# First-FFN results scattered to token rows in place of gathered slots, on one Trainium2 core

## The chip, the cores and the metric

The kernel runs on one core of one Trainium2 chip. The metric is device time in microseconds; the times below are of three runs of the kernel before. Profiles show one execution under the hardware profiler. Engines are named as in the profile: PE (TensorE), DVE (VectorE), ACT (ScalarE), POOL (GpSimd), SP (SyncE, which here only issues transfers).

## What is computed

Two pre-norm blocks on 4096 tokens (16 x 256) of width 128, each an attention and a mixture-of-experts FFN with a residual:

```python
x = x + _L0_attn_ref(_layernorm(x), ...)   # gated linear attention
x = x + _L0_ffn_ref(_layernorm(x), ...)    # 64 experts, top 3, 64 places each
x = x + _L1_attn_ref(_layernorm(x), ...)   # latent attention, 16 heads, causal
x = x + _L1_ffn_ref(_layernorm(x), ...)    # 8 experts, top 2
```

The change is around the first FFN. A token's three choices get a place in their expert in token order; choices beyond place 63 are dropped and count zero:

```python
pos = (jnp.cumsum(oh, axis=0) * oh).sum(-1) - 1
valid = pos < C
buf = jnp.zeros((E, C, D), x.dtype).at[fe, pos].set(xf[tok], mode='drop')
...
rows = y[fe, jnp.minimum(pos, C - 1)] * (fg * valid.astype(x.dtype))[:, None]
out = jnp.zeros_like(xf).at[tok].add(rows)
```

## The kernel before

The tokens are cut into 8 groups of 512 (4 tiles of 128). The program has four stages, one after the other, and each engine has its own program for each stage, written as steps over the groups with lags between the engines.

*Attention 0 and router* (about 0 to 208 us). Besides the attention, the router picks three experts per token and gives each choice a place (`pos0`). Per group PE makes 24 small products (`tabulate`, L1726 ff.) that write token numbers into a table of 64 expert places by 32 expert pairs, DVE adds them to `table` (L1164), and L1188 turns the table into `sid`, the token of each slot. SP stores the normalised tokens to `xf_rows` (L462), one transfer per group. Before these, SP queues the first eight pairs' weights and 17 MB of zeros for the second FFN's rows (L459).

*First FFN* (about 208 to 306 us). 64 experts are taken as 32 pairs. For each pair, POOL gathers 128 token rows into one of four buffers `xs` (L617, waiting on SP's stores of all tokens and on PE's transposition four pairs earlier); PE transposes them (L1770), multiplies by w1 (L1777) and, after a gelu on ACT (L832) and a copy and an addition on DVE, by w2 (L1795); DVE adds the bias into one of four buffers `ys` (L1212); SP stores the 128 result rows to `slots_out` in slot order (L452) and then loads the weights eight pairs ahead (L447, L448, two transfers of 512 KB).

*Transition* (about 306 to 366 us). When all stores have landed, SP loads constants (L473, L476), DVE makes masks and the gates (to L1259, which multiplies the gates by `valid`), and ACT and PE fold weights (`wf`, L1262, L841 to L846). `slots()` (L1153 ff.), on DVE within the FFN loop, has turned each choice into a slot number `gslot`. POOL gathers three rows per token by `gslot` into `R`, 12 gathers of 128 rows per group (L636), and DVE adds them to `X` times the gates (L1275 for group 0, L1291 later), then the norm statistics (L1001 to L1013), POOL's power (L574), ACT's scaling (L853) and PE (L1840) start attention 1.

*Attention 1* (about 330 to 753 us). Eight steps of eight head pairs. In each step POOL has, in an order written by hand, the 12 gathers of a later group's results (two per pair in pairs 0 to 5, paced by ACT's exponentials), 16 causal masks (L673), and 8 scatters of an earlier group's routed rows for the second FFN (L653). SP has the key fills (L493, L494) and stores of parts (L482).

*Second FFN* (about 753 to 911 us). SP loads tiles of 128 routed rows (L515) once the scatters of the groups up to 5 have landed (`s_scat1`, L527), PE transposes them (L2021) and so on; POOL scatters the results (L704).

The gathers and masks of attention 1 on POOL are laid out by these lines:

```python
if i < 6:
    slots_of += [paced(4 * i), gathered(next(g_next)), masked(i, 0), scattered(next(s_next)), masked(i, 1), gathered(next(g_next))]
else:
    slots_of += [masked(i, 0), masked(i, 1)]
if i in (4, 5):
    slots_of.append(scattered(next(s_next)))
```

Of the kernel before, what the change touches and what calls it, by code (L numbers as in the profile page):

```python
# [25 lines left out]
ALU = mybir.AluOpType  # L26
# [12 lines left out]
GT = 4  # L39
# [44 lines left out]
NPLACE = NTOK * K1  # L84
PAIRS = RING // 2
# [65 lines left out]
def build(nc, x, first_w, first_b, w1, b1t, w2, b2, second_w, W1t, W2t, out, const, masks, rope):  # L151
    with ExitStack() as ctx:
# [7 lines left out]
        xf_rows = nc.dram_tensor("xf_rows", [NTOK, P], F32).ap()  # L160
        slots_out = nc.dram_tensor("slots_out", [NSLOT0, P], F32).ap()
# [33 lines left out]
        gslot = sb("gslot", [P, NT, K0], U32)  # L195
        valid = sb("valid", [P, NT, K0])
        pos0 = sb("pos0", [P, NT, K0])
        ix0 = sb("ix0", [P, NT, K0], BF16)
        first_slot = sb("first_slot", [P, NT, K0])
# [3 lines left out]
        table = sb("table", [P, NPAIR])  # L203
        sid = sb("sid", [P, NPAIR], U32)
        rs0 = sb("rs0", [P, NT])
# [39 lines left out]
        ohp = eb("ohp", [P, GT, K0, E0])  # L245

# [105 lines left out]
        s_put = [sem("s_put0"), sem("s_put1")]  # L352
# [10 lines left out]
        s_gat = [sem("s_gat0"), sem("s_gat1")]  # L363
        s_radd, s_gslot = sem("s_radd"), sem("s_gslot")
# [8 lines left out]
        s_fill, fill_from = [[sem(f"s_fill{i}") for i in range(RD)], s_yo], [0, 16 * (NPAIR // NQ)]  # L373
# [3 lines left out]
        s_tok, tok_end = s_gat + s_put, 16 * (NPAIR // NQ)  # L377
        s_put = s_put + s_gat
        put_from = [tok_end] * 2 + [tok_end + 16 * K0 * 2 + 16 * GT * K0 * (NG // 2 - 1 + p) for p in range(2)]
# [12 lines left out]
        s_zero1 = sem("s_zero1")  # L392
# [34 lines left out]

        def blocks(ap2, m):

            return ap2.rearrange("p (c two m) -> p c two m", two=2, m=m)  # L430
# [3 lines left out]
        def _(sp):  # L434
# [23 lines left out]
            for a in range(8):  # L458
                sp.dma_start(z1[4 * a:4 * a + 4].rearrange("a p n -> p a n"), zrow[:].unsqueeze(1).broadcast_to([P, 4, 8 * PX])).then_inc(s_zero1, 16)  # L459
            for g in range(NG):  # L460
                sp.wait_ge(s_xf, g + 1)
                sp.dma_start(xf_rows[g * GN:(g + 1) * GN, :].rearrange("(t p) d -> p t d", p=P), xf[:, g % 2]).then_inc(s_xfst[g % 2], 16)  # L462
# [63 lines left out]
            sp.wait_ge(s_zero1, 16 * 8)  # L526
# [18 lines left out]
            for q in range(NQ1):  # L545
                sp.wait_ge(s_put[q], put_from[q] + 16 * len(range(q, ND1, NQ1)))
# [11 lines left out]
        def _(pool):  # L558
# [54 lines left out]
            for pair in range(NPAIR):  # L613
                q = pair % NQ
                if pair >= NQ:
# [4 lines left out]
                    bounds_check=NTOK - 1, oob_is_err=False).then_inc(s_tok[q], 16)  # L620


            pool.wait_ge(s_gslot, 1)
            for q in range(NQ):
                pool.wait_ge(s_yo[q], 16 * (NPAIR // NQ))

            def is_first(g):
                return isinstance(g, int) and g == 0

            def gather_rows(grp, t, k):  # L630
                if t == 0 and k == 0:
                    if at_second(grp.g):
                        scale_shift(3, Group(0, 0, 0))
                    if after(grp.g, 2):
                        pool.wait_ge(s_radd, grp.g - 1)
# [1498 lines left out]
```

## Time and profile before

| | us |
|---|---|
| median of 3 runs | 869.48 |
| lowest, highest | 865.39, 870.73 |
| span of the profiled execution | 934.2 |

The profiled execution is 64.7 us (7.4%) longer than the median; only its span is given, so this stands for its time. Times inside the trace are counted from the span's start. A row of an order of time has its start, its duration, the engine and the line; "[4.14 <-DMA ...]" is the idle time of that engine just before and what ended it. A row with "xN" joins N instructions. In the chain of waits, each row is what the next one waited for.

### The profile page before, as it was taken

To read this page: it belongs to the slowest core of one execution; us is meant where nothing else is said; L and a number is where in the kernel's file an instruction comes from. 1 tells how busy PE (TensorE), PEld (TensorE's weight loads), DVE (VectorE), ACT (ScalarE), POOL (GpSimd) and SP (SyncE) were. 2 spreads that over 40 slices of the span, in tenths; PEclk is the share of its full clock that TensorE was granted. 3 is DMA by queue.
4 is the path that set the end of the run, shared out by engine and by line. 5 is a ranking of instruction groups with operands and counts; after the bars stand their busy time and mean duration, and the time that the engine had idled before them with its cause. 6 is when DMAs were issued, how large, how long until landed. Compare 5 with 4: busy or idle time off the path is not lost.

```text
span 934.2 us, 19818 instructions
## 1 busy us (share of the span) xinstructions
PE 749.0 (80%) x6004; PEld 508.0 (54%) x6004; DVE 622.9 (67%) x2777; ACT 411.4 (44%) x989; POOL 421.6 (45%) x603
## 2 busy tenths in 40 slices
PE   6888888779999163778887978889898868889980
PEld 3556666534556022556666656666676645446650
DVE  4479999665666334777886877778787736535546
ACT  3366665431222240454554544455554434334444
POOL 2254554325330564534465564634242435555550
PEclk9799999799999585799998998979899989999995
DMA  9999000004997241277745564545455112222218
GB/s 204 371 406 357 13 13 24 13 12 162 402 405 288 67 140 34 81 199 245 200 131 163 149 179 135 150 132 158 141 162 141 42 41 57 66 66 78 71 51 269
DMA packets 83752, 140.57 MB, mean 150 GB/s; under 512 B 11042, under 2 KB 42792, under 8 KB 83398
## 3 DMA queue, kind: packets, MB, share of 16 engines
q1 hardware_dynamic: 74086, 121.96, 40.6%
q0 software_dynamic: 8416, 16.86, 6.3%
q8 instruction: 51, 0.84, 0.4%
q10 hardware_dynamic: 1152, 0.52, 0.2%
q14 instruction: 47, 0.39, 0.1%
HBM read 72.36 MB, written 44.83 MB: 125 GB/s over the span
## 4 chain that ended last, share of the span: by engine, by line
PE 48%; DVE 22%; issue 13%; DMA 5%; ACT 5%; SPq 3%; another core or an unknown queue 2%; POOL 1%; POOLq 0%; DVEq 0%; ACTq 0%
PE banks L1885 6%; PE banks L2025 3%; PE banks L1777 3%; PE bank L1795 3%; PE bank L1645 3%; PE bank L1910 3%; PE bank L1927 3%; DVE sb_scratch L1338 2%; PE bank L2039 2%; PE bank L1911 2%; DMA sb_S<-sb_mT 2%; DVE sb_st L1001 2%; PE bank L1946 1%; DVE sb_scratch L1336 1%
## 5 line engine op out<-in xcount | busy, mean ns | idle before, releaser
L899 ACT ACTIVATE sb_PT<-bank 128x384 f32<-128x384 f32 x256 | 121.4, 491 | 141.6 <-PE bank L1913 67.5
L1885 PE MATMUL banks<-sb_S 120*128 120x256 f32 x512 | 125.3, 329 | 29.6 <-DVE sb_mx L1338 16.0
L636 POOL DMA_INDIRECT sb_R<-slots_out,sb_gslot x96 | 98.7, 1028 | 87.4 <-ACT sb_PT L899 42.3
L1336 DVE CUSTOM_DVE_ANT_0 sb_scratch<-banks,sb_maskq 128x128 bf16<-128x128 f32 x256 | 74.0, 289 | 84.7 <-PE banks L1885 55.7
L1910 PE MATMUL bank<-sb_S 122*128 122x256 f32 x256 | 102.7, 401 | 13.2 <-DMA sb_S<-sb_mT 6.6
L1885 PEld LDWEIGHTS banks<-sb_S 120*128 120x128 f32 x512 | 85.6, 208 | 49.7 <-issue 33.4
L1338 DVE CUSTOM_DVE_ANT_0 sb_scratch<-banks,sb_maskq 128x256 bf16<-128x256 f32 x256 | 107.5, 420 | 0.0
L673 POOL TENSOR_SCALAR_AFFINE_SELECT sb_PT<-sb_PT 128x256 f32<-128x256 f32 x128 | 52.7, 414 | 110.6 <-ACT sb_PT L899 107.8
L704 POOL DMA_INDIRECT rows_out<-sb_yd,sb_dest x71 | 69.1, 973 | 58.2 <-DVE sb_dest L1541 38.2
L2025 PE MATMUL banks<-sb_w1d,sb_xdT 128*128 x142 | 76.5, 621 | 1.7 <-issue 1.4
L1911 PE MATMUL bank<-sb_S 122*128 122x256 f32 x256 | 75.6, 295 | 0.0
L653 POOL DMA_INDIRECT rows_in<-sb_xg,sb_srow x64 | 63.8, 997 | 22.2 <-issue 19.3
L1910 PEld LDWEIGHTS bank<-sb_S 122*128 122x128 f32 x256 | 52.3, 204 | 27.2 <-issue 15.4
L1533 DVE TENSOR_TENSOR sb_ac<-banks,sb_sg 128x256 f32<-128x256 f32 x71 | 30.1, 424 | 47.4 <-ACT sb_sg L942 33.9
L942 ACT ACTIVATE sb_sg<-banks 128x256 f32<-128x256 f32 x71 | 27.4, 385 | 70.0 <-PE banks L2025 55.6
L1911 PEld LDWEIGHTS bank<-sb_S 122*128 122x128 f32 x256 | 52.9, 207 | 7.3 <-issue 7.3
L832 ACT ACTIVATE sb_gT<-sb_hT 128x512 f32<-128x512 f32 x32 | 20.2, 630 | 78.8 <-DVE sb_hT L1202 66.9
L617 POOL DMA_INDIRECT sb_xs<-xf_rows,sb_sid x32 | 32.2, 1007 | 47.5 <-PE banks L1770 20.9
L2039 PEld LDWEIGHTS bank<-sb_w2d,sb_acT 128*128 128x128 f32 x284 | 37.9, 193 | 16.3 <-issue 14.9
L2039 PE MATMUL bank<-sb_w2d,sb_acT 128*128 x284 | 45.6, 284 | 0.0
L1645 PE MATMUL bank<-sb_Q,sb_K 128*64 128x64 f32 x768 | 36.1, 242 | 11.0 <-DVE sb_K L1076 7.1
L574 POOL TENSOR_TENSOR sb_rs<-sb_ve,sb_mhalf 128x4 f32<-128x4 f32 x32 | 33.3, 1040 | 25.7 <-DVE sb_ve L1013 25.7
(325 smaller groups left out, 1764.8 us busy)
## 6 DMA issues: line engine op xcount, KB each, us to landing
sb_S<-sb_RR SPq DMA_DIRECT2D x56, 384.0 KB
rows_in<-sb_zrow SPq DMA_DIRECT2D x8, 2080.0 KB, 24.9
sb_w1r<-w SPq DMA_DIRECT2D x32, 512.0 KB
sb_w2r<-w SPq DMA_DIRECT2D x32, 512.0 KB
sb_S<-parts SPq DMA_DIRECT2D x128, 96.0 KB
parts<-sb_qkh SPq DMA_DIRECT2D x32, 256.0 KB
sb_xd<-rows_in SPq DMA_DIRECT2D x71, 65.0 KB
parts<-sb_qkl SPq DMA_DIRECT2D x16, 256.0 KB
```

The lines of the kernel that those rows point to most:

```text
L636: pool.indirect_dma_start(out=R[:, grp.par, t * K0 + k, :], out_offset=None, in_=slots_out[:, :], in_offset=bass.IndirectOffsetOnAxis(ap=g ...
L653: pool.indirect_dma_start(out=rows1_in[:, :], out_offset=bass.IndirectOffsetOnAxis(ap=srow1[:, p, t, k:k + 1], axis=0), in_=xg[:, p, t, :] ...
L704: pool.indirect_dma_start(out=rows1_out[:, :], out_offset=bass.IndirectOffsetOnAxis(ap=dest[:, t:t + 1], axis=0), in_=yd[:, t % NQ1, :], i ...
L899: act.activation(PT[:, i % 2, n, :], bank[4 + n % 2][:, P:512], ACT.Exp, scale=SCORE_SCALE).then_inc(s_exp, 1)
L1336: dve.tensor_tensor_reduce(spare[:, 0:P], own[:, P:2 * P], maskq[:, 0], 1.0, MASKED, ALU.add, ALU.max, accum_out=m[:, n // GB, n % GB, 0:1])
L1338: dve.tensor_tensor_reduce(spare[:, P:], own[:, 2 * P:], maskq[:].rearrange("p a b -> p (a b)"), 1.0, MASKED, ALU.add, ALU.max, accum_out= ...
L1645: last = pe.matmul(bank[6 - lv % 2 if lv else 1][h * HB:(h + 1) * HB, t * HB:(t + 1) * HB], K[:, p, mine], Q[:, p, mine], start=True, stop ...
L1885: last = pe.matmul(bank[b][:, c * 2 * P:(c + 1) * 2 * P], SQ[0:KM, 2 * r + h, n0:n0 + P], keys, start=(c == 0), stop=(c == 1), skip_group_ ...
L1910: pe.matmul(bk[:, 0:2 * P], k1, q, start=True, stop=False, skip_group_check=True)
L1911: last = pe.matmul(bk[:, 2 * P:4 * P], k0, q, start=False, stop=(n < BY_POOL), skip_group_check=True)
L2025: pe.matmul(bank[1 + p][:], xdT[:, p], w1d[:, bass.ds(e, 1), :].rearrange("p o n -> p (o n)"), start=True, stop=True).then_inc(s_h, 1)
L2039: last = pe.matmul(bank[6 + p][:, 0:P], acT[:, p, c * P:(c + 1) * P], w2d[:, bass.ds(e, 1), c, :].rearrange("p o n -> p (o n)"), start=(c ...
```

## The change

1. `slots_out`, the 32 stores of slots, `slots()` with `gslot` and `valid`, and the 96 gathers by `gslot` are gone. POOL scatters the 128 results of each pair straight to `rows0_out`, a row per token and choice, by `place0` (new L650); the groups' `R` are then loaded with plain transfers by SP (new L482), two halves for group 0 and one transfer of 768 KB for each later group.
2. Places never written must be zero (dropped choices): SP clears `rows0_out` in 8 transfers of 768 KB (new L462) from a block of zeros that DVE sets at its start (new L991). `xf_rows` gets one row of zeros in its middle for slots without a token; token numbers from 2048 on move by one (`token_row`).
3. POOL's order in the first FFN: the first eight pairs' token gathers, then for each pair its scatter and the token gather eight pairs ahead.
4. The table keeps the three choices apart (128 x 96; PE's 24 products per group write three column ranges, t inside k). DVE reduces it over the choices ahead of `sid`, and after `sid` five small operations make `place0`. Slots without a token get a place out of bounds.
5. ACT's fill of two columns of `V1` (L845, L846) moves ahead of the copies of `wkvdT` and `wf`.
6. POOL in attention 1: no gathers and no pacing; both masks, then one scatter, in each of the eight pairs.

```diff
-            def store(pair, q):
-                sp.wait_ge(s_ys, pair + 1)
-                sp.dma_start(slots_out[bass.ds(pair * P, P), :], ys[:, q, :]).then_inc(s_yo[q], 16)
...
+            def clear_results(g):
+                first = token_row(g) * K0
+                sp.dma_start(rows0_out[first:first + GN * K0, :].rearrange("(p a b) d -> p a (b d)", p=P, a=K0),
+                             zblock[:].unsqueeze(1).broadcast_to([P, K0, GT * P])).then_inc(s_zero, 16)
...
-            for pair in range(NPAIR):
-                store(pair, pair % NQ)
-                if pair + PAIRS < NPAIR:
-                    weights(pair + PAIRS, pair % PAIRS)
+            for pair in range(NPAIR - PAIRS):
+                sp.wait_ge(s_ys, pair + 1)
+                weights(pair + PAIRS, pair % PAIRS)
             for q in range(NQ):
                 sp.wait_ge(s_yo[q], 16 * (NPAIR // NQ))
+
+            def results_in(g, t0, t1, signal):
+                first = (token_row(g) + t0 * P) * K0
+                sp.dma_start(R[:, g % 2, t0 * K0:t1 * K0].rearrange("p (t k) d -> p t (k d)", k=K0),
+                             rows0_out[first:first + (t1 - t0) * P * K0, :].rearrange("(t p k) d -> p t (k d)", p=P, k=K0)).then_inc(signal, 16)
+
+            results_in(0, 0, GT // 2, s_gat[0])
+            results_in(0, GT // 2, GT, s_gat[1])
...
+            def group_results(grp):
+                if grp.g > 0:
+                    if grp.g > 1:
+                        sp.wait_ge(s_radd, grp.g - 1)
+                    results_in(grp.g, 0, GT, s_gat[grp.par])
+
             slots_of = []
             for i in range(ND):
+                if i == 1:
+                    slots_of.append((group_results, 0))
...
+            def results_of(pair):
+                q = pair % NQ
+                pool.wait_ge(s_ys, pair + 1)
                 pool.indirect_dma_start(
-                    out=R[:, grp.par, t * K0 + k, :], out_offset=None, in_=slots_out[:, :],
-                    in_offset=bass.IndirectOffsetOnAxis(ap=gslot[:, grp.g * GT + t, k:k + 1], axis=0),
-                    bounds_check=NSLOT0 - 1, oob_is_err=False).then_inc(s_gat[t // 2 if is_first(grp.g) else grp.par], 16)
+                    out=rows0_out[:, :], out_offset=bass.IndirectOffsetOnAxis(ap=place0[:, pair:pair + 1], axis=0),
+                    in_=ys[:, q, :], in_offset=None, bounds_check=(NTOK + 1) * K0 - 1, oob_is_err=False).then_inc(s_yo[q], 16)
+
+            pool.wait_ge(s_zero, zero_end)
+            for pair in range(2 * NQ):
+                tokens_of(pair)
+            pool.wait_ge(s_sid, 2)
+            for pair in range(NPAIR):
+                results_of(pair)
+                if pair + 2 * NQ < NPAIR:
+                    tokens_of(pair + 2 * NQ)
...
-                if i < 6:
-                    slots_of += [paced(4 * i), gathered(next(g_next)), masked(i, 0), scattered(next(s_next)), masked(i, 1), gathered(next(g_next))]
-                else:
-                    slots_of += [masked(i, 0), masked(i, 1)]
-                if i in (4, 5):
-                    slots_of.append(scattered(next(s_next)))
+                slots_of += [masked(i, 0), masked(i, 1), scattered(i)]
...
             dve.wait_ge(s_tadd, NG)
-            dve.tensor_scalar(sid[:], table[:], float(NTOK // 2), None, ALU.add).then_inc(s_sid, 1)
+            link(dve.tensor_reduce(named[:, 0], table[:].rearrange("p k n -> p n k"), AX.X, ALU.add))
+            dve.tensor_scalar(sid[:], named[:, 0], float(NTOK // 2), None, ALU.add).then_inc(s_sid, 1)
```

POOL around the first FFN. Before, the token gathers (`sb_xs`) run on alone to the gathers of results:

```order
L617 DMA sb_xs<-xf_rows,sb_sid 128x128 [waits s_xfst0,s_xfst1,s_sid,s_count]
L617 DMA sb_xs<-xf_rows,sb_sid 128x128 x3
L617 DMA sb_xs<-xf_rows,sb_sid 128x128 [waits s_xsTp] x28
L636 DMA sb_R<-slots_out,sb_gslot 128x128 [waits s_yo2,s_yo3,s_yo1,s_zero1,s_yo0,s_gslot]
L636 DMA sb_R<-slots_out,sb_gslot 128x128 x11
L574 TENSOR_TENSOR sb_rs<-sb_ve,sb_mhalf 128x4 [waits s_ve3]
```

After, scatters of results (`rows_out<-sb_ys`) stand between them:

```order
L642 DMA sb_xs<-xf_rows,sb_sid 128x128 [waits s_xfst1,s_xfst0,s_zero,s_sid,s_count]
L642 DMA sb_xs<-xf_rows,sb_sid 128x128 x3
L642 DMA sb_xs<-xf_rows,sb_sid 128x128 [waits s_xsTp] x4
L650 DMA rows_out<-sb_ys,sb_place 12291x128 [waits s_ys,s_sid]
L642 DMA sb_xs<-xf_rows,sb_sid 128x128 [waits s_xsTp]
L650 DMA rows_out<-sb_ys,sb_place 12291x128 [waits s_ys]
```

The pair of rows L642, L650 goes on for 24 pairs, then eight scatters follow. The token gather of pair 8 waited for a transposition only and now stands behind the scatter of pair 0, which waits for that pair's result.

SP after the last weights of the first FFN. Before, the last stores and then the constants:

```order
L452 DMA slots_out<-sb_ys 128x128 [waits s_ys] x8
L473 DMA sb_wc<-second_w 128x904 [waits s_yo2,s_yo3,s_yo1,s_yo0]
L473 DMA sb_rope<-rope 128x256
L476 DMA sb_S<-sb_onerow 1x8x512 [waits s_pre]
L476 DMA sb_S<-sb_onerow 1x8x512
```

After, the loads of results (`sb_R<-rows_out`), of group 0 in halves, then of groups 1 and 2:

```order
L482 DMA sb_R<-rows_out 128x2x384 [waits s_yo2,s_yo3,s_yo1,s_yo0]
L482 DMA sb_R<-rows_out 128x2x384
L490 DMA sb_wc<-second_w 128x904
L490 DMA sb_rope<-rope 128x256
L493 DMA sb_S<-sb_onerow 1x8x512 [waits s_pre]
L493 DMA sb_S<-sb_onerow 1x8x512
L482 DMA sb_R<-rows_out 128x4x384
L482 DMA sb_R<-rows_out 128x4x384 [waits s_radd]
```

The same semaphores (`s_yo`) now wait for POOL's scatters, and the constants stand behind the two halves.

POOL in a full step of attention 1, the end of its eight pairs (`sb_PT` masks, `rows_in` scatters of routed rows). Before:

```order
L636 DMA sb_R<-slots_out,sb_gslot 128x128 [waits s_exp]
L673 AFFINE_SELECT sb_PT<-sb_PT 128x256 [waits s_exp]
L653 DMA rows_in<-sb_xg,sb_srow 32768x130
L673 AFFINE_SELECT sb_PT<-sb_PT 128x256 [waits s_exp]
L636 DMA sb_R<-slots_out,sb_gslot 128x128
L653 DMA rows_in<-sb_xg,sb_srow 32768x130
L673 AFFINE_SELECT sb_PT<-sb_PT 128x256 [waits s_exp] x2
L574 TENSOR_TENSOR sb_rs<-sb_ve,sb_mhalf 128x4 [waits s_ve3]
L576 TENSOR_TENSOR sb_nb<-sb_nm,sb_rs 128x4 [waits s_rs3]
L673 AFFINE_SELECT sb_PT<-sb_PT 128x256 [waits s_exp] x2
```

After:

```order
L674 DMA rows_in<-sb_xg,sb_srow 32768x130
L688 AFFINE_SELECT sb_PT<-sb_PT 128x256 [waits s_exp] x2
L674 DMA rows_in<-sb_xg,sb_srow 32768x130
L599 TENSOR_TENSOR sb_rs<-sb_ve,sb_mhalf 128x4 [waits s_ve3]
L601 TENSOR_TENSOR sb_nb<-sb_nm,sb_rs 128x4 [waits s_rs3]
L688 AFFINE_SELECT sb_PT<-sb_PT 128x256 [waits s_exp] x2
L674 DMA rows_in<-sb_xg,sb_srow 32768x130
```

The last scatter of a step stood in its sixth pair and now stands behind the masks of its eighth.

## Rows read from the trace of the kernel before

**Rows 1.** The page: span, busy time of each engine, and POOL's gathers of results.

```profile
span 934.2 us, 19818 instructions
...
PE 749.0 (80%) x6004; PEld 508.0 (54%) x6004; DVE 622.9 (67%) x2777; ACT 411.4 (44%) x989; POOL 421.6 (45%) x603
...
L636 POOL DMA_INDIRECT sb_R<-slots_out,sb_gslot x96 | 98.7, 1028 | 87.4 <-ACT sb_PT L899 42.3
```

**Rows 2.** The chain of waits, end of the first FFN: start us, us, what.

```profile
305.34 0.30 DVE sb_ys L1212
305.66 1.53 DMA slots_out<-sb_ys
...
314.67 2.51 DMA sb_R<-slots_out,sb_gslot
```

**Rows 3.** Order of time on DVE, ScalarE and SP in the transition.

```profile
312.87 0.20 DVE L1262 COPY sb_wf<-sb_wc 128x64 f32<-128x64 f32 x1 [1.70 <-DMA sb_S<-sb_onerow]
317.21 2.33 DVE L1275 SCALAR_TENSOR_TENSOR sb_X<-sb_R,sb_gates,sb_X 128x128 f32<-128x128 f32 x6 [4.14 <-DMA sb_R<-slots_out,sb_gslot]
325.20 2.29 DVE L1275 SCALAR_TENSOR_TENSOR sb_X<-sb_R,sb_gates,sb_X 128x128 f32<-128x128 f32 x6 [5.67 <-DMA sb_R<-slots_out,sb_gslot]
...
315.46 2.65 ACT L845 ACTIVATE sb_V<-sb_cst 128x2944 f32<-128x2944 f32 x1
...
309.23 1.54 SPq L476 DMA_DIRECT2D sb_S<-sb_onerow  x2
```

**Rows 4.** Windows: us, busy us of each engine (x), clock, DMA share, GB/s.

```profile
95.00:200.00 105.00, 89.26 (x972) 61.49 (x973) 87.50 (x310) 58.71 (x138) 47.99 (x97) 0.95 0.05 17
208.00:224.00 16.00, 15.46 (x95) 6.94 (x92) 6.17 (x15) 1.26 (x2) 10.27 (x10) 1.00 0.16 42
224.00:300.00 76.00, 76.00 (x665) 42.56 (x665) 50.64 (x112) 17.58 (x28) 21.96 (x22) 1.00 0.98 376
```

**Rows 5.** Order of time, DVE L1212 (pairs 0, 3), PE L1770 (pairs 8, 11).

```profile
223.18 0.29 DVE L1212 TENSOR_TENSOR sb_ys<-bank,sb_b_b 128x128 f32<-128x128 f32 x1 [2.05 <-remote]
...
229.42 0.29 DVE L1212 TENSOR_TENSOR sb_ys<-bank,sb_b_b 128x128 f32<-128x128 f32 x1 [0.40 <-issue]
...
228.02 0.33 PE L1770 MATMUL banks<-sb_cst,sb_xs 128*128 128x128 f32 x1
...
236.66 0.33 PE L1770 MATMUL bank<-sb_cst,sb_xs 128*128 128x128 f32 x1
```

**Rows 6.** Waits of DVE, 330:366 and 753:911 (us, times, longest); window 330:366.

```profile
DVE sb_scratch L1336 <- remote: 16.6, 3, 10.2
...
DVE sb_acT L1537 <- remote: 9.9, 4, 3.5
...
330.00:366.00 36.00, 15.16 (x58) 7.44 (x56) 8.58 (x25) 9.70 (x15) 24.92 (x26) 0.74 0.39 110
```

**Rows 7.** The chain of waits, start of the first FFN.

```profile
207.56 0.19 DVE sb_sid L1188
...
208.70 2.65 DMA sb_xs<-xf_rows,sb_sid
```

**Rows 8.** The chain of waits while w1d (2 MB) is loaded.

```profile
409.49 6.12 DMA sb_S<-sb_mT
```

**Rows 9.** End of attention 1: order of time, POOL and SP; chain.

```profile
740.30 1.04 POOL L653 DMA_INDIRECT rows_in<-sb_xg,sb_srow  x1 [0.17 <-issue]
...
750.31 0.41 POOL L673 TENSOR_SCALAR_AFFINE_SELECT sb_PT<-sb_PT 128x256 f32<-128x256 f32 x1 [0.87 <-ACT sb_PT L899]
...
744.30 16.87 SPq L515 DMA_DIRECT2D sb_xd<-rows_in  x5
...
753.80 0.80 PE banks L2021
...
765.15 1.79 DMA sb_xd<-rows_in
```

**Rows 10.** Groups of instructions, POOL, 224:300: busy us, mean ns, idle before.

```profile
L617 POOL DMA_INDIRECT sb_xs<-xf_rows,sb_sid x22 | 22.0, 998 | 40.9 <-PE banks L1770 20.9 <-PE bank L1770 20.0
```

More of the change, by code:

```diff
@@ L84 @@
 NPLACE = NTOK * K1
+NO_ROW = 32768.0
 PAIRS = RING // 2
@@ L202, in build @@
         diag_m = sb("diag_m", [P, HB])
-        table = sb("table", [P, NPAIR])
+        table = sb("table", [P, K0, NPAIR])
+        named = sb("named", [P, 4, NPAIR])
         sid = sb("sid", [P, NPAIR], U32)
+        place0 = sb("place0", [P, NPAIR], U32)
         rs0 = sb("rs0", [P, NT])
@@ L351, in build @@
         s_xfst = [sem("s_xfst0"), sem("s_xfst1")]
-        s_put = [sem("s_put0"), sem("s_put1")]
+        s_put = [sem(f"s_put{i}") for i in range(NQ1)]
         c_F, c_G, c_H, c_W = sem("c_F"), sem("c_G"), sem("c_H"), sem("c_W")
@@ L612, in _, with tokens_of @@
                 pool.wait_ge(s_xfst[p], 16 * (NG // 2))
-            for pair in range(NPAIR):
+            def tokens_of(pair):
                 q = pair % NQ
@@ L661, in routed @@
                 scatter_rows(grp.par, t, k)
-            def paced(n):
-                def stage(grp):
-                    if n or after(grp.g, 1):
-                        pool.wait_ge(s_exp, 4 * ND * grp.g + n)
-                return stage, NOW
             def masked(i, n):
@@ L1163, in tabulate @@
                     dve.wait_ge(s_tadd, g)
-                dve.tensor_tensor(table[:], table[:], router_bank(g)[:, 0:NPAIR], ALU.add).then_inc(s_tadd, 1)
+                dve.tensor_tensor(table[:], table[:], router_bank(g)[:, 0:K0 * NPAIR].rearrange("p (k n) -> p k n", k=K0), ALU.add
+                                  ).then_inc(s_tadd, 1)
             def lev(n):
@@ L1185, in _ @@
             tabulate(last)
+            link = Chain(dve, s_tadd, 0, NG + 5, first=NG)
             dve.wait_ge(s_tadd, NG)
-            dve.tensor_scalar(sid[:], table[:], float(NTOK // 2), None, ALU.add).then_inc(s_sid, 1)
+            link(dve.tensor_reduce(named[:, 0], table[:].rearrange("p k n -> p n k"), AX.X, ALU.add))
+            dve.tensor_scalar(sid[:], named[:, 0], float(NTOK // 2), None, ALU.add).then_inc(s_sid, 1)
+            link(dve.tensor_scalar(named[:, 2:4], table[:, 1:K0], 0.0, None, ALU.not_equal))
+            link(dve.scalar_tensor_tensor(named[:, 2], named[:, 3], 2.0, named[:, 2], ALU.mult, ALU.add))
+            link(dve.tensor_scalar(named[:, 1], named[:, 0], 0.0, NO_ROW, ALU.is_equal, ALU.mult))
+            link(dve.scalar_tensor_tensor(named[:, 2], named[:, 0], float(K0), named[:, 2], ALU.mult, ALU.add))
+            link.end()
+            dve.scalar_tensor_tensor(place0[:], named[:, 2], float(K0 * (NTOK // 2)), named[:, 1], ALU.add, ALU.add).then_inc(s_sid, 1)
             def tokens_in(pair, i):
@@ L1230, in _ @@
                     outputs(pair - 1)
-                if pair == NQ:
-                    slots()
-            link = Chain(dve, c_T, 0, 7)
+            link = Chain(dve, c_T, 0, 6)
             for q in range(NQ):
@@ L1728, in tabulate @@
                 pe.wait_ge(s_lgc, g + 1)
-                for t in range(GT):
-                    for k in range(K0):
+                for k in range(K0):
+                    for t in range(GT):
                         for h in range(2):
-                            last = pe.matmul(router_bank(g)[h * CAP:(h + 1) * CAP, 0:NPAIR], oa[:, t, k], ohid[:, t, k, h::2],
-                                             start=(t == 0 and k == 0), stop=(t == GT - 1 and k == K0 - 1), skip_group_check=True)
+                            last = pe.matmul(router_bank(g)[h * CAP:(h + 1) * CAP, k * NPAIR:(k + 1) * NPAIR], oa[:, t, k], ohid[:, t, k, h::2],
+                                             start=(t == 0), stop=(t == GT - 1), skip_group_check=True)
                 last.then_inc(s_tbl, 1)
```

86 lines of the change are left out of this document (37 added, 49 removed).

## The prediction

> **What bounds the kernel now.** I read the page first. TensorE is busy for 749.0 us of the span of 934.2 us, GpSimd (POOL) for 421.6 us, of which the 96 gathers of first-FFN results are 98.7 us at 1028 ns each [rows 1]. A share of busy time over four stages does not say what a gather costs, so next came the chain of waits around the end of the first FFN [rows 2], then each engine's order of time there [rows 3]. The reader is to see that for 20 us nothing but gathers and the sums fed by them is on the chain: the last result of pair 31 is ready at 305.34 + 0.30 = 305.64, its store lands at 307.19, twelve gathers leave POOL one per 1.30 us, the DVE adds six results from 317.21 and the other six from 325.20, and ends at 327.50.
>
> Next I took the FFN stage by windows: TensorE is busy for 76.00 of 76.00 us from 224 to 300, with DMA at 0.98 [rows 4]. There the pace is TensorE's, 2.88 us per pair (three pairs from 228.02 to 236.66) [rows 5], and POOL issues one gather per pair. Whatever POOL gets to do more there is free only while its tokens come in time. In attention 1 the waits of TensorE name no gather, so most of the 84 gathers of groups 1 to 7 are hidden, with one exception that is the third thing to see: from 330 to 366 the DVE waits 16.6 us in three waits for "remote", a releaser the trace has no instruction for, while POOL is busy 24.92 of 36.00 us with back-to-back gathers [rows 6]. From 420 to 753 no such wait stands, and from 753 to 911, where POOL scatters densely, 9.9 us do.
>
> **Transition, removed and added.** Before: 305.64 to 327.50 [rows 2, 3]. After, in steps. POOL starts the last scatter about 0.95 us after the result (from the end of the token numbers at 207.75 to the gather at 208.70, [rows 7]). An indirect transfer lands 2.51 to 2.65 us after its start with the queues empty [rows 2, 7], so the last scatter lands at 305.64 + 0.95 + 2.6 = 309.2; the store landed at 307.19, so everything behind it is 2.0 us later. SP then issues the two half loads of group 0 (384 KB each) ahead of the constants, and both have landed by about 313, at the stage's own 376 GB/s (0.79 MB in 2.1 us) behind a landing of 1.5 us like the store's. That is no longer last: the DVE first copies into wf at 312.87, released by the onerow transfers that SP issues at 309.23 [rows 3]; with the shift of 2.0 this is 314.9. Then 0.2 us for the copy and 12 sums at 0.39 (six in 2.33): 4.7 us, end at 319.8. Gain 327.5 - 319.8 = 7.7 us. Bounds: 5 (loads as slow as a 6.1 us transfer under load, [rows 8]) to 9.5 (scatter landing as quickly as the store's 1.53). The multiplication by valid (0.26 us) lies ahead of the same wait and is worth nothing. ScalarE's fill of 2.65 us at 315.46 moves ahead of its copies, into its wait; nothing waited for it, so 0, and the copies are not later than the shift.
>
> **First FFN.** Off: 32 stores of 64 KB on SP, whose cost there was nothing because TensorE did not wait. On: 32 scatters of about 1.0 us on POOL, each with 0.3 us behind it, so POOL works 2 x 1.3 = 2.6 of each 2.88 us. The order excerpt shows the point: gather p+8 now stands behind scatter p, which waits for pair p's result. The time between that result and the transposition that needs the gather is 228.02 - 223.47 = 4.55 us for pair 0 and 236.66 - 229.71 = 6.95 us from pair 2 on [rows 5], that is 2.41 pitches. The round trip: 0.95 (wake-up) + 1.3 (scatter) + landing. The landing is not shown under the weight stream; from below it is the empty-queue 2.6, from above 2.6 plus one pair's weights in front, 1.05 MB at 376 GB/s = 2.8, so 5.4, and the slowest small transfer under a big load is 6.12 [rows 8]. I take 5.1 as near the loaded end, since DMA is at 0.98. Then 7.3: the first gather behind a scatter is 7.3 - 4.55 = 2.8 late, and later pairs lack 0.35 us over 2.41 pitches, 0.15 per pair. But a late pair also lets the weight queue run empty, which shortens the landing, so of 22 x 0.15 = 3.2 I keep a small part: 3.0 in all; bounds 0 and 16 (at 6.12). SP's weights now wait for the result alone and are issued no later.
>
> The Trainium skill ("DMA: Bandwidth & Descriptors", Queues, rings and completion order) says that each DMA engine takes turns between queue rows packet by packet, so a gather on POOL's queue would not stand behind SP's whole backlog. By that the landing is nearer 2.6 and this term 0, and the forecast 3 us lower; no row here times a gather under the weights, so it stays open.
>
> **Table and token numbers.** The 24 small products per group are as many as before. The add is 128x96 instead of 128x32, and a reduction stands ahead of the token numbers: the token numbers themselves take 0.19 us now [rows 7], and a reduction of such a table with the wider add should take about twice that (an estimate from that row): +0.4 us on the path to the first gather; bounds 0 and 1. The five operations for the result places follow the token numbers and lie beside the first gather's 2.65. The clears (6.3 MB) and their block lie at the start and from 95 to 200 us, where DMA is at 0.05 [rows 4], so 0; without that cover 6.3 MB would be some 16 us of queue.
>
> **Attention 1 on POOL and SP.** One 768 KB load per group on SP, issued a step ahead of its sums: 0.6 us of queue, 0. It is queued ahead of the key fills; these have a pair's slack, and what they cost if that is gone is about 2 us per group, kept in the range. POOL's scatters of routed rows are spread over all eight pairs, after both masks. That matters once: SP's first tile of the second FFN waits for group 5's last scatter. It starts at 740.30 and the tile is issued at 744.30; the last mask ends at 750.72 [rows 9], so the new scatter starts near 750.9, the tile is issued 4.0 later at 754.9 and lands 1.8 later [rows 9], at 756.7. TensorE asks for it at 753.80. Cost 2.9, less the last group's own waits beside it: +2.6; bounds 0 and 4.
>
> **The remote waits.** The 24 back-to-back gathers of groups 1 and 2 go. If they hold up TensorE's signals, 16.6 us go with them; if the waits come from the recording (the profiled execution is 934.2 - 869.5 = 64.7 us over the median) or from the first use of that code, nothing goes. Ends 0 and -16.6; the excess is 7% over the whole span, so much of such unexplained waiting can't be in the timed runs. I take a third, -5.5.
>
> **Sum.** -7.7 + 3.0 + 0.4 + 2.6 - 5.5 = -7.2 us in the profiled execution. All terms but the last are instruction times and landings and should hold in a timed run: 869.5 - 7.2 = 862.3, say 862.
>
> **Rivals.** *All remote waits go.* For: they coincide with POOL's indirect transfers in two stages, and none stands where these are thin. Against: the first ten gathers of the FFN also run close together, and TensorE is busy for 15.46 of the 16 us from 208 to 224 beside them [rows 4]; and the extra 64.7 us. Then -7.7 + 3.0 + 0.4 + 2.6 - 16.6 = -18.3: 851, from 846 to 856.
> *The gathers were hidden and the rest pays back.* No remote wait goes: -1.7, so 868, from 865 to 873. For: no wait of TensorE in attention 1 names a gather. The load that replaces the gathers could also be late, which leaves less.
> *POOL becomes the pacer of the first FFN.* One mechanism: token gathers behind scatters, with a landing as in [rows 8]. Round trip 0.95 + 1.3 + 6.12 = 8.4 against 6.95, 0.6 per pair over 22 pairs, 13 and the first 3: +16 - 7.7 + 0.4 + 2.6 = +11.3, so 881, from 875 to 888. It decides from a landing above 4.7. For: DMA at 0.98 and POOL at 2.6 of 2.88. Against: a slower pace itself empties the queues.
> POOL's gathers in the FFN take 998 ns each [rows 10] with the DVE busy for 50.64 of 76.00 us [rows 4], so no blocking shows there. The Trainium skill ("SBUF — State Buffer", SBUF: two separate sides) warns that a DVE copy in its two-port mode shuts GpSimd out while it writes descriptors; by that the scatters would lengthen and the last rival would gain, but those rows don't bear it out.
>
> **Chances and range.** Forecast 0.33 (857 to 865), all remote waits gone 0.28, hidden 0.22, POOL as pacer 0.17. A measurement of this kernel tells about 1%, 8.7 us, from no change. Faster by more (below 860.8): the second case and over a third of the first, 0.42; slower by more (above 878.2): most of the last, 0.14; within: 0.44. The range from 847 to 880 leaves out the fast end of the second case and the slow end of the last.
>
> **What would show it.** In the changed profile: the sums of group 0 ending 14 to 15 us after the last result instead of 21.9; TensorE's windows of the first FFN still near 2.88 us per pair, with one gap of 2 to 3 us before the ninth transposition; the first tile's transposition some 2 to 3 us after the last values; and the DVE's first score maxima within 3 us of the score products. A pitch above 3.1 us in the FFN makes the last rival right; an unchanged remote wait, the hidden case.

## The result and the profile after

The changed kernel takes 865.04 us in the median of 20 runs (855.86 to 870.75), the kernel before 870.03 in 20 runs (865.39 to 878.1). The ratio, taken over fast runs alone (two of the 20 of the changed kernel count as slow), is 0.993, with a 95% interval from 0.990 to 0.996: 5 us faster by the medians and 6 by the ratio, within the 1% that was called no change. A second series gave 0.991 [0.988, 0.994].

The forecast was 862, a fall of 7.2 us. The sum came near; one of its terms stood on a cause that was not there, as the experiments show. The median lies where the range of the forecast (857 to 865) meets that of the hidden case (865 to 873), so the time alone does not tell these two apart. The profiled execution of the changed kernel:

```profile
span 863.1 us, 19656 instructions
...
PE 727.2 (84%) x6004; PEld 497.7 (58%) x6004; DVE 619.9 (72%) x2780; ACT 409.9 (47%) x989; POOL 353.6 (41%) x539
...
L650 POOL DMA_INDIRECT rows_out<-sb_ys,sb_place x32 | 32.3, 1010 | 28.7 <-DVE sb_ys L1224 17.6
```

The execution that the rows ahead of the prediction come from took 934.2 us [rows 1], 56 us more than the slowest of the 20 runs, so a second profile of the kernel before was taken as the first experiment. It is the one that "before" means from here on:

```profile
span 869.0 us, 19818 instructions
...
PE 723.8 (83%) x6004; PEld 497.4 (57%) x6004; DVE 622.9 (72%) x2777; ACT 409.8 (47%) x989; POOL 421.8 (49%) x603
```

Stage by stage, worked out from the ends and starts of single rows (token numbers: the end of `sid` on DVE; last result: the end of the last `ys` on DVE; sums: the end of group 0's twelfth; group 1, 2: TensorE's first input transposition of that group, L1840 before and L1851 after; first tile: its transposition, L2021 before and L2032 after). "Again" is a second profile of the changed kernel, from the second series:

```
                                     before   after   after, again
start to token numbers                207.1    206.9      206.2
token numbers to last result           97.4    102.6       99.0
last result to group 0's sums          21.8     16.1       15.7
sums to group 1's transposition        38.4     33.4       34.5
group 1's to group 2's                 43.8     42.3       42.6
group 2's to the first tile           307.2    307.4      302.8
first tile to the end                 153.3    154.4      154.5
span                                  869.0    863.1      855.2
```

So 1.6 to 5.2 us are lost in the first FFN, and about 6 are won in the transition and 5 to 6.5 at the start of attention 1. From group 2 on, before and after are alike, and the two executions of the changed kernel differ by 4.6 us there.

The end of the first FFN and the transition in the chain of waits of the changed kernel (start us, us, what), against [rows 2, 3]:

```profile
292.38 5.67 DMA sb_xs<-xf_rows,sb_sid
...
310.24 2.25 DMA rows_out<-sb_ys,sb_place
...
315.34 5.42 DMA sb_S<-sb_onerow
...
320.86 0.20 DVE sb_wf L1271
...
325.22 0.36 DVE sb_X L1286
```

This token gather, issued under the weight stream, lands in 5.67 us; it is one that TensorE waited for, so a late one. The last scatter starts 0.78 us after the last result (309.46) and lands in 2.25. The sums then wait for the onerow transfer, which takes 5.42 us behind the loads of results, and end at 325.58. The copy into `wf` that this transfer releases comes 11.4 us after the last result; before it came 7.0 us after it (311.48 and 304.53).

TensorE in the first FFN by windows (columns as in [rows 4]), and what it waits for from 208 to 310 us (us in total, times, longest):

```profile
224.00:300.00 76.00, 71.53 (x623) 39.88 (x622) 46.55 (x99) 15.33 (x25) 48.38 (x48) 1.00 0.96 361
```

```profile
PE banks L1781 <- DMA sb_xs<-xf_rows,sb_sid: 3.3, 5, 1.0
PE bank L1781 <- DMA sb_xs<-xf_rows,sb_sid: 1.8, 5, 0.8
```

It idles 4.5 us of the 76, 4.3 of them for tokens, in gaps of at most 1.0 us. These are at most ten gaps for the 24 gathers that stand behind a scatter.

Pair 0's result and pair 8's transposition before, then the transpositions of pairs 8 and 31 in the changed kernel:

```profile
219.68 0.29 DVE L1212 TENSOR_TENSOR sb_ys<-bank,sb_b_b 128x128 f32<-128x128 f32 x1 [0.40 <-PE bank L1795]
226.92 0.33 PE L1770 MATMUL banks<-sb_cst,sb_xs 128*128 128x128 f32 x1
```

```profile
226.73 0.33 PE L1781 MATMUL banks<-sb_cst,sb_xs 128*128 128x128 f32 x1
298.10 0.33 PE bank L1781
```

From pair 8 to pair 31 that is 3.10 us per pair; it was 2.95 in the second profile of the changed kernel and is 2.88 in both profiles before.

### The profile page after: what moved, and what is told of

Read it like the earlier page. It is cut to its first block, busy times and chain, and to the rows that moved or that the text cites. A ratio compares the mean times of both kernels' runs of the same rounds, so it can differ in the third digit from the quotient of the medians.

```text
span 863.1 us, 19656 instructions
## 1 busy us (share of the span) xinstructions
PE 727.2 (84%) x6004; PEld 497.7 (58%) x6004; DVE 619.9 (72%) x2780; ACT 409.9 (47%) x989; POOL 353.6 (41%) x539
## 4 chain that ended last, share of the span: by engine, by line
PE 49%; DVE 26%; DMA 9%; issue 7%; ACT 4%; POOL 3%; SPq 1%; POOLq 0%; ACTq 0%; DVEq 0%
PE banks L2036 6%; PE banks L1896 6%; DMA sb_xs<-xf_rows,sb_sid 4%; PE bank L2050 3%; PE bank L1938 3%; PE bank L1656 3%; DVE sb_scratch L1349 3%; PE bank L1921 3%; DVE sb_st L1009 2%; PE bank L1922 2%; POOL rows_out L650 2%; DVE sb_scratch L1347 2%; PE bank L1957 2%; PE bank L2042 2%; DMA sb_S<-parts 1%
## 5 line engine op out<-in xcount | busy, mean ns | idle before, releaser
L1896 PE MATMUL banks<-sb_S 120*128 120x256 f32 x512 | 121.4, 320 | 18.2 <-DVE sb_mx L1349 14.4
L1921 PE MATMUL bank<-sb_S 122*128 122x256 f32 x256 | 100.2, 392 | 9.4 <-DMA sb_S<-sb_mT 5.2
L1347 DVE CUSTOM_DVE_ANT_0 sb_scratch<-banks,sb_maskq 128x128 bf16<-128x128 f32 x256 | 74.1, 289 | 44.0 <-PE banks L1896 35.4
L1896 PEld LDWEIGHTS banks<-sb_S 120*128 120x128 f32 x512 | 82.2, 200 | 37.9 <-issue 20.0
L1922 PE MATMUL bank<-sb_S 122*128 122x256 f32 x256 | 74.1, 290 | 0.0
L1921 PEld LDWEIGHTS bank<-sb_S 122*128 122x128 f32 x256 | 51.4, 201 | 23.1 <-ACT sb_PT L906 12.3
L1922 PEld LDWEIGHTS bank<-sb_S 122*128 122x128 f32 x256 | 51.6, 202 | 7.0 <-issue 7.0
L949 ACT ACTIVATE sb_sg<-banks 128x256 f32<-128x256 f32 x71 | 27.3, 385 | 59.6 <-PE banks L2036 58.8
L599 POOL TENSOR_TENSOR sb_rs<-sb_ve,sb_mhalf 128x4 f32<-128x4 f32 x32 | 33.2, 1037 | 47.4 <-DVE sb_ve L1021 47.4
L1656 PEld LDWEIGHTS bank<-sb_Q,sb_K 128*64 128x64 f32 x768 | 28.2, 146 | 28.7 <-DVE sb_K L1084 21.9
L650 POOL DMA_INDIRECT rows_out<-sb_ys,sb_place x32 | 32.3, 1010 | 28.7 <-DVE sb_ys L1224 17.6
L2050 PE MATMUL bank<-sb_w2d,sb_acT 128*128 x284 | 43.5, 276 | 0.5 <-DVE sb_acT L1548 0.5
```

The source lines that it names most:

```text
L1347: dve.tensor_tensor_reduce(spare[:, 0:P], own[:, P:2 * P], maskq[:, 0], 1.0, MASKED, ALU.add, ALU.max, accum_out=m[:, n // GB, n % GB, 0:1])
L1656: last = pe.matmul(bank[6 - lv % 2 if lv else 1][h * HB:(h + 1) * HB, t * HB:(t + 1) * HB], K[:, p, mine], Q[:, p, mine], start=True, stop ...
L1896: last = pe.matmul(bank[b][:, c * 2 * P:(c + 1) * 2 * P], SQ[0:KM, 2 * r + h, n0:n0 + P], keys, start=(c == 0), stop=(c == 1), skip_group_ ...
L1921: pe.matmul(bk[:, 0:2 * P], k1, q, start=True, stop=False, skip_group_check=True)
L1922: last = pe.matmul(bk[:, 2 * P:4 * P], k0, q, start=False, stop=(n < BY_POOL), skip_group_check=True)
L2050: last = pe.matmul(bank[6 + p][:, 0:P], acT[:, p, c * P:(c + 1) * P], w2d[:, bass.ds(e, 1), c, :].rearrange("p o n -> p (o n)"), start=(c ...
```

## The experiments

**The kernel before, a second profile.** No edit.

> The kernel before, unchanged, profiled a second time. Its first profiled execution took 934.2 us where the timed runs take 870. Theory A (the three waits of the DVE for 'remote', 16.6 us between 330 and 366 us, belong to that one execution): the second profile is near 870 us, has no wait for 'remote' over 1 us there, and the DVE's first score maxima start within 4 us of the score products. Theory B (24 back-to-back gathers on POOL hold up TensorE's signals): the waits stand again at the same place, some 10 us or more. From the second profile I also take the stage times of before: first FFN from the token numbers to the last result near 98 us, last result to the end of group 0's sums near 22 us.

Theory A held. The DVE's waits from 326 to 366 us in this execution:

```profile
DVE sb_qkl L1320 <- ACT sb_qkh L876: 6.8, 2, 6.4
DVE sb_scratch L1336 <- PE banks L1885: 3.7, 5, 2.4
DVE sb_X L1291 <- DMA sb_R<-slots_out,sb_gslot: 2.7, 1, 2.7
DVE sb_RR L1315 <- ACT sb_RR L869: 1.9, 1, 1.9
```

No wait for "remote" is left, where the first execution had 16.6 us of it [rows 6]. That these waits came with the long execution and not with the gathers as such is shown; what held up that execution is not. With them gone another wait shows at the same place. POOL in order of time, before:

```profile
360.64 1.01 POOL L636 DMA_INDIRECT sb_R<-slots_out,sb_gslot  x1 [0.30 <-issue]
361.67 1.04 POOL L574 TENSOR_TENSOR sb_rs<-sb_ve,sb_mhalf 128x4 f32<-128x4 f32 x1
```

and after:

```profile
354.91 1.01 POOL L599 TENSOR_TENSOR sb_rs<-sb_ve,sb_mhalf 128x4 f32<-128x4 f32 x1 [26.16 <-DVE sb_ve L1021]
```

L574 (L599 after) is the norm's power for group 1. Before, it runs 0.02 us behind the last of the 24 gathers of groups 1 and 2, 35.4 us after group 0's sums; after, 29.3 us after them, when its input is there. TensorE waits for what follows from it (ACT's `xa`), in its waits of attention 1 before and after:

```profile
PE banks L1840 <- ACT sb_xa L853: 4.9, 1, 4.9
```

```profile
PE banks L2032 <- DMA sb_xd<-rows_in: 2.8, 1, 2.8
...
PE banks L1851 <- ACT sb_xa L860: 2.1, 1, 2.1
```

The gathers show at one more place. Group 0's first score products need key parts that SP loads from memory (`sb_S<-parts`), and TensorE waits longer for them before than after (330 to 372 us):

```profile
PE banks L1885 <- DMA sb_S<-parts: 2.3, 1, 2.3
```

```profile
PE banks L1896 <- DMA sb_S<-parts: 1.0, 1, 1.0
```

**Tokens ahead of scatters.** In POOL's loop over the pairs:

```diff
-                results_of(pair)
                 if pair + 2 * NQ < NPAIR:
                     tokens_of(pair + 2 * NQ)
+                results_of(pair)
```

> The changed kernel with POOL's order in the first FFN turned round: token gather p+8 ahead of scatter p. The changed kernel's profile has 102.6 us from the token numbers to the last result, 4.7 more than before, with TensorE waiting for tokens from pair 8 on. Theory A (tokens are late because they stand behind a scatter that waits for a result): the stage falls to 98 us, the waits for tokens go, and the time falls by 4 to 5 us against the changed kernel, about 10 to 11 against before (ratio about 0.988). Theory B (POOL's amount of work and the load on the DMA queues, whatever the order): the stage stays at 101 to 103 and the time within 1 us of the changed kernel (ratio about 0.993).

The ratio to before was 0.986 [0.980, 0.992]. The stage is back at 97.4 us, as before, with the same 32 scatters on POOL. TensorE has no idle time in a window of the same length and 0.7 us of waits for tokens:

```profile
229.00:305.00 76.00, 76.00 (x675) 43.30 (x676) 49.55 (x106) 16.56 (x27) 49.26 (x49) 1.00 0.93 363
```

```profile
PE banks L1781 <- DMA sb_xs<-xf_rows,sb_sid: 0.7, 1, 0.7
```

The kernel before has as little:

```profile
PE banks L1770 <- DMA sb_xs<-xf_rows,sb_sid: 0.2, 1, 0.2
```

Theory A: it was the place behind the scatter, not POOL's load (49.26 of 76 us busy here, too). Three more kernels below have this order, and the stage is 97.4 us in each of them.

**Group 0's sums ahead of the constants.** On DVE, the wait and the copy behind the twelve sums; on SP, group 1's load waits for them:

```diff
-            dve.wait_ge(s_w2c, 64)
-            dve.tensor_copy(wf[:, 2 * P + 2 * DR:], wqr_sb).then_inc(s_pre, 1)
...
                 link.end()
+                dve.wait_ge(s_w2c, 64)
+                dve.tensor_copy(wf[:, 2 * P + 2 * DR:], wqr_sb).then_inc(s_pre, 1)
                 dve.sem_inc(s_radd, 1)
...
-                    if grp.g > 1:
-                        sp.wait_ge(s_radd, grp.g - 1)
+                    sp.wait_ge(s_radd, grp.g - 1 if grp.g > 1 else 1)
```

> The changed kernel with the DVE's copy into wf, and its wait for the constants, moved behind group 0's sums; group 1's load of results waits for these sums. In the changed kernel the sums start at 320.97, released by the onerow transfer, while the loads of results land by about 317. Theory A (the constants, not the results, are last ahead of the sums): the sums start about 4 to 5 us earlier after the last result (7 to 8 us after it instead of 11.5) and the time falls by 4 us against the changed kernel (ratio to before about 0.988). Theory B (what follows is bound by TensorE's fold of the constants, also behind them): the sums start earlier but the first attention products do not, and the time stays (ratio about 0.993).

The ratio was 0.987 [0.981, 0.993]. DVE in order of time:

```profile
316.09 4.62 DVE L1282 SCALAR_TENSOR_TENSOR sb_X<-sb_R,sb_gates,sb_X 128x128 f32<-128x128 f32 x12 [0.51 <-DMA sb_R<-rows_out]
320.74 0.19 DVE L1285 COPY sb_wf<-sb_wc 128x64 f32<-128x64 f32 x1
```

The last result ended at 309.0, so the sums start 7.1 us after it instead of 11.5 and end 11.7 after it instead of 16.1. Theory A in the main: TensorE's first transposition of group 0 comes 18.0 us after the last result, where it came 21.3 us after it in both profiles of the changed kernel, so 3.3 of the 4.4 us arrive there. About 1 us is lost again between the sums and this transposition (6.3 us instead of 5.2 and 5.6), as theory B would have it for the whole.

**Routed scatters early.** In POOL's attention 1:

```diff
-            slots_of = []
+            slots_of, s_next = [], iter(range(GT * K1))
...
-                slots_of += [masked(i, 0), masked(i, 1), scattered(i)]
+                if i < 6:
+                    slots_of += [masked(i, 0), scattered(next(s_next)), masked(i, 1)]
+                else:
+                    slots_of += [masked(i, 0), masked(i, 1)]
+                if i in (4, 5):
+                    slots_of.append(scattered(next(s_next)))
```

> The changed kernel with the routed rows' scatters of attention 1 in pairs 0 to 5 again, two in pairs 4 and 5, as in the kernel before. Theory A (the last scatter of group 5 decides when the first tile of the second FFN lands): TensorE's wait of 2.8 us for the first tile goes, and the time falls by 2 to 3 us against the changed kernel (ratio to before about 0.990). Theory B (the second FFN is bound behind its start): the wait goes and comes back as another, the time within 1 us of the changed kernel (ratio about 0.993).

The ratio was 0.986 [0.981, 0.992]. TensorE's first tile (order of time) follows its work without idle time, against 2.79 us of waiting in the changed kernel's row above:

```profile
697.30 0.33 PE L2037 MATMUL banks<-sb_cst,sb_xd 128*128 128x128 f32 x1
```

**The control.** No edit to the changed kernel.

> The changed kernel, unchanged, as the control on this chip and a second profile of it. All theories: ratio to before about 0.993, stage times as in its first profile within some 2 us (first FFN 102.6, last result to the end of group 0's sums 16.1, first score products to the first tile of the second FFN 366).

0.991 [0.988, 0.994]; the stages stand in the table. The first FFN was 99.0 there and not 102.6, so the loss to late tokens is not the same in each execution (100.8 to 103.5 in five other kernels with the same order).

**Norm power first, in the kernel before.** In the first gather of group 2, and taken out of its old place:

```diff
+                    if grp.g == 2:
+                        scale_shift(3, Group(0, 1, 0))
...
-                if not is_first(grp.g):
+                if grp.g > 1:
```

> The kernel before with one move on POOL: the norm's power for group 1 ahead of group 2's twelve gathers instead of behind them. In the second profile of before this power runs at 361.67, right behind the 24 gathers of groups 1 and 2, and TensorE waits 4.90 us for what follows from it; in the changed kernel it runs 29.3 us after group 0's sums instead of 35.4 and the wait is 2.11. Theory A (the gathers cost at this one place): TensorE's wait falls to about 2 and the time by 3 to 5 us (ratio 0.995). Theory B (the place is covered by other work of TensorE): the time stays within 1 us (ratio 1.000), and the gain of the changed kernel in attention 1 is spread over all groups.

Neither: the ratio was 1.016 [1.010, 1.022], 1.6% slower. TensorE's wait for `xa` did fall to 2.1, but another came (waits of TensorE in attention 1):

```profile
PE banks L1887 <- DVE sb_mx L1340: 28.1, 15, 12.6
...
PE banks L1842 <- ACT sb_xa L855: 2.1, 1, 2.1
```

Group 2's gathers now start at 358.78 instead of ending by 361.65, its sums on DVE wait for them, and the score maxima queue behind those sums for 12.6 us. So the time of this run does not measure what the late power cost. Its first step does: from group 0's first transposition to group 1's it takes 30.5 us, where before takes 33.4 and the changed kernel 28.2 and 28.9. The late power is thus 2.9 us of the difference, about as much as the wait for `xa` fell (4.9 to 2.1). The wait for the key parts stayed at 2.3. The run also shows that on POOL the power and group 2's gathers can't both be in time: whichever goes second is late.

**Gathers put back into the changed kernel.** Three runs add gathers of 128 rows to POOL that nothing reads; SP's loads of results stay, so these kernels move more than before. The core of the edit, with the groups that differ between the runs:

```diff
+            def spare_gather(n):
+                def stage(grp):
+                    if not 0 < grp.g < 3 or n == GT * K0 - 1:
+                        return
...
+                    pool.indirect_dma_start(
+                        out=spare_rows[:, grp.par, n, :], out_offset=None, in_=xf_rows[:, :],
+                        in_offset=bass.IndirectOffsetOnAxis(ap=sid[:, n:n + 1], axis=0),
+                        bounds_check=NTOK, oob_is_err=False).then_inc(s_spare[grp.par], 16)
```

Groups 1 to 7:

> The changed kernel with 77 gathers put back on POOL in attention 1: 11 of 128 rows per group for groups 1 to 7, at the places and with the pacing of before, from the normalised tokens into a tile that nothing reads; no result depends on them. Those of groups 1 and 2 run ahead of the norm powers here, so the cost that the other run measures is not in it. Theory A (gathers on POOL delay masks and signals in every group): first score products to first tile 3 to 6 us longer than in the changed kernel, ratio to before about 0.998. Theory B (hidden in the steady state): within 1 us of the changed kernel, ratio about 0.993.

Groups 1 and 2 at the start, ahead of group 1's norm power:

> The changed kernel with 22 gathers put back on POOL at the start of attention 1 only, behind group 0's norm power and ahead of group 1's, as before (11 per group for groups 1 and 2, from the normalised tokens into a tile that nothing reads). In the changed kernel the power for group 1 runs 29.3 and 30.4 us after group 0's sums in two profiles; 22 gathers at 1.31 us behind the power of group 0 end 32.4 us after them, so the power is 2 to 3 us late (before: 35.4 us with 24). Theory A (these gathers delay group 1's norm and with it TensorE): first to second group of TensorE's input transpositions 30.5 to 32 us instead of 28.2 to 28.8, time 2 to 3 us above the changed kernel, ratio to before about 0.995. Theory B (covered): no more than 0.5 us, ratio about 0.992.

Groups 3 to 7:

> The changed kernel with 55 gathers put back on POOL in attention 1 for groups 3 to 7 only, 11 per group at the places and with the pacing of before, into a tile that nothing reads. The run with 77 gathers was 7 us slower than the changed kernel, but its profile shows the loss in the first two groups (+1.2 and +3.5 us) and not later. Theory A (hidden in the steady state): groups 3 on as long as in the changed kernel, 43 to 46 us each, ratio to before 0.992 to 0.995. Theory B (each group pays for its gathers): ratio 0.997 or more. The first of these gathers, group 3's, fall beside the masks of group 0, so a loss of up to 3 us may stand in the second and third group under A too.

From TensorE's first input transposition of one group to that of the next, groups 0 to 7, in one profile each (the differences of their starts), with the ratio to before:

```
before          33.4 43.8 45.7 43.4 47.1 47.3 43.5
after           28.2 42.3 45.6 43.2 45.4 43.4 45.5   0.993 [0.990, 0.996]
after, again    28.9 42.6 45.5 43.2 46.5 43.2 43.1   0.991 [0.988, 0.994]
groups 1 to 7   29.8 45.9 46.4 43.4 44.9 43.8 45.2   1.000 [0.997, 1.003]
groups 1 and 2  30.8 42.7 45.4 42.8 45.5 43.4 43.1   0.989 [0.983, 0.994]
groups 3 to 7   28.7 44.5 46.8 45.8 43.5 44.1 45.4   0.995 [0.991, 0.998]
```

The start behaves as theory A said: 22 gathers make the first step 30.8 us, and POOL's order of time has the power right behind them:

```profile
359.80 1.00 POOL L712 DMA_INDIRECT sb_spare_rows<-xf_rows,sb_sid  x1 [0.30 <-issue]
360.83 1.05 POOL L601 TENSOR_TENSOR sb_rs<-sb_ve,sb_mhalf 128x4 f32<-128x4 f32 x1
```

```profile
PE banks L1877 <- ACT sb_xa L886: 3.0, 1, 3.0
PE banks L1922 <- DMA sb_S<-parts: 2.3, 1, 2.3
```

The wait for `xa` is 3.0 where it was 2.1 without gathers and 4.9 with the 24 of before; two more gathers, at 1.31 us each, would make the step the 33.4 of before. The wait for the key parts is back at 2.3. It is 2.2 or 2.3 in all four kernels with gathers at this place, and 1.0 or 1.1 in the changed kernel, with tokens ahead and with groups 3 to 7 alone. The time, though, did not rise (0.989, in a series without a run of the changed kernel), so these 2 us are seen in the profile alone. For groups 3 to 7 the ratio lies at the edge of what A allowed: some 2 us each stand in the second and fourth step, and later ones vary by 2 to 4 us in kernels with and without gathers. The run with all 77 lost 0.9% against the control of its series, clear of both intervals and about the whole gain of the change; its profile shows 4 to 5 us of it in the first two steps. So the gathers are not quite hidden while attention 1 starts; what they cost later, if anything, is below what these runs tell apart.

**All edits together.** Tokens ahead, sums ahead and routed scatters early:

> The changed kernel with all three edits: tokens ahead of scatters, group 0's sums ahead of the constants, routed scatters early. Theory A (three separate places on one chain): the gains add, 5.2 + 4.4 + 2.8 = 12.4 us below the changed kernel, ratio to before about 0.979. Theory B (they share a limit behind them, as TensorE's own work in attention 1): less than two thirds of it, ratio 0.984 or more.

> The changed kernel with all three edits once more. Theory A (the gains add): ratio to before about 0.979; Theory B: 0.984 or more. The first run gave 0.981.

0.981 [0.976, 0.986] and, in another series, 0.974 [0.969, 0.980]; the mean of 0.978 is what the three stage gains add up to. This version beats both kernels (854.83 and 851.69 us). The intervals of the single edits overlap those of the changed kernel, so what each saves is read from its stage; the gain of all three is clear of them. Without the early scatters:

> The changed kernel with two of the three edits: tokens ahead of scatters and group 0's sums ahead of the constants, the routed scatters late as in the changed kernel. Theory A (the first tile's wait of 2.5 to 2.9 us is all that the late scatters cost): TensorE's wait for the first tile stands, ratio to before about 0.983, 0.003 above the version with all three. Theory B (the tail costs more than its wait): 0.986 or more.

0.982 [0.977, 0.987] beside 0.974 in that series: 0.008 apart, 0.004 by the mean of both runs of the whole, where the wait alone makes 0.003. The intervals overlap, so more than the wait is not shown.

## Why the prediction was right or wrong

- **Transition, -7.7.** Measured -5.7 and -6.1. The mechanism was right: one chain of twelve gathers at 1.30 us gone, 4.6 us of sums left. The last scatter landed in 2.25 us after 0.78, better than 2.6 after 0.95. Too small was the wait behind it: that the loads of results are no longer last was right, but the onerow transfer was taken to land 2 us later and no more. Behind two loads of results it took 5.42 us, and the copy that it releases came 4.4 us later. So the sums ended 16.1 and 15.7 us after the last result, not 14 to 15.
- **First FFN, +3.0.** Measured +5.2 and +1.6 (+3.4 to +6.1 in five other kernels with the same order). The reason, gathers behind scatters, is shown by turning the order. The round trip was 0.79 + 1.32 + 5.67 = 7.8 us (290.27 to 298.05 for one late pair) against 7.3 forecast and 6.95 to spare. The step that failed is the first late gather, which held 2.8 of the 3.0 us: in the changed kernel pair 8's transposition starts 7.04 us after pair 0's result, 0.1 us late. The 4.55 us of margin for pair 0 [rows 5] came from a result that was late in the long execution (2.05 us for "remote" in that very row); in the second profile pair 0's result ends at 219.97 and pair 8's transposition starts at 226.92, the usual 6.95. The loss is made of small gaps at later pairs instead, of which the forecast had kept 0.2 us. That the size lies between the two measured ones is luck.
- **The landing under load.** The Trainium skill ("DMA: Bandwidth & Descriptors", Queues, rings and completion order) has the engines take turns between queue rows, from which I drew a landing near 2.6. The chain shows 5.67, so here a gather did pay for the weights, and the term was not 0. The measurement decides against that landing; whether the engines take turns it does not show.
- **Token numbers and clears, +0.4 and 0.** Token numbers end at 206.9 and 206.2 against 207.1: nothing to be seen beside the spread of this stage (205.4 to 212.0 over the profiles of the changed kernel and its variants).
- **First tile, +2.6.** Measured 2.79 and 2.91 of waiting, gone with the scatters early.
- **The remote waits, -5.5.** Wrong as a cause. The waits belonged to one long execution, and no share of them stands in the second profile, whose time is that of the timed runs. What the profiles show in their place is -5.0 and -3.9 up to group 1's transposition and about -1.3 more to group 2's. Of the first, 2.8 us are group 1's norm power behind the gathers (4.9 to 2.1 us of waiting) and 1.2 or 1.3 the wait for the key parts; the rest has no cause shown. That the size agreed is luck. The hidden case was right that no such wait had to go, and wrong that the gathers were hidden. I had said that attention 1's gathers were hidden, as no wait of TensorE named one; the gather stood two steps up the chain, ahead of the instruction that TensorE's releaser waited for.
- **The load per group, 0.** The 0.6 us of queue were too few: at the 376 GB/s used for the halves, 768 KB are 2.1 us, and the loads took 6.9 and 6.1 us in the median to land. The term holds all the same, as no wait of the DVE in attention 1 names them.
- **POOL as pacer.** Its mechanism came in part, its size did not. The landing of the late gathers was above the 4.7 us named for it, and the first profile's 3.10 us per pair stand at the sign of 3.1; but the loss was 5.2 us and not 16, with 2.95 us per pair and 1.6 us in the second. POOL itself was not the limit: the scatters took 1010 ns, and POOL with 49 of 76 us kept up once the order was turned. The blocking of GpSimd by DVE copies of which the Trainium skill warns ("SBUF — State Buffer", SBUF: two separate sides) does not show in these durations. The DVE's copies there read matmul results (`sb_hs<-banks`), and whether any ran in the mode that the page means is not shown.

## What to carry to other kernels

Set a profiled execution's time beside the timed runs before reading a wait from it; where it is far above them, profile again, as its waits can also sit in a margin that looks structural. An instruction that waits for a late result must stand behind the look-ahead work on its queue, not ahead of it: the same 64 transfers of POOL left the stage at 97.4 us in one order and cost 2 to 6 us in the other. That no engine waits for a transfer by name doesn't make the transfer hidden; look at what stands behind it on the issuing engine.

## What the runs showed of the hardware

One execution of the same kernel took 934.2 us and had waits of up to 10.2 us without a releaser in the trace; another took 869.0 and had none. A gather of 128 rows landed in 2.65 us with the queues empty [rows 7] and, where TensorE waited for it under the weight stream, in 5.67. Two profiles of the changed kernel differ by 7.9 us, 4.6 of them between group 2 and the first tile, where TensorE's granted clock was at half for 27.3 us in the longer and 12.5 us in the shorter (the time at 1.2 instead of 2.4 GHz in the clock's record). Ahead of the first of these falls, at 521.5 us of the longer, TensorE was busy for 8.96 of 11.5 us, and for 6.80 of 6.80 us while at half.
